# Attention scores on the diagonal's upper neighbour taken in the projection, and one score step less per chunk

## The chip, the core and the metric

The kernel runs on one core of a Trainium2 chip. The metric is the device time of one execution, in microseconds (us). Before the change it is 2828.12 us, the median of three runs (2825.63 to 2830.33).

## What is computed

A transformer layer over `x` of shape (2, 2048, 256): attention with relative positions in 16 heads of 16 columns, layer norm, a mixture of 8 experts of which each token takes 2, and layer norm again. Only the attention matters here:

```python
Q, K, V = (x @ Wq), (x @ Wk), (x @ Wv)          # per head: (B, H, S, 16)
r = _sinusoid_rel_pos(S, dk)                     # (S, 16)
term1 = einsum('bhqd,bhkd->bhqk', Q, K)
term2 = einsum('bhqd,kd->bhqk', Q, r)
term3 = einsum('hd,bhkd->bhk', u, K)[:, :, None, :]
term4 = einsum('hd,kd->hk', v, r)[None, :, None, :]
scores = (term1 + term3 + _rel_shift(term2 + term4)) / sqrt(dk)
attn = softmax(scores)                           # _rel_shift pads one column, reshapes, drops one row
out = einsum('bhqk,bhkd->bqhd', attn, V)
```

`_rel_shift` makes three kinds of scores: keys up to the query use the query's own turned vector, keys from two behind it on use that of the next query, and the single key right behind the query has no position term at all. These single scores, one for each query, are what the change is about.

## The kernel before, in words

**Projection** (`stage_project`). Each of the 2 batches has 4 chunks of 512 tokens, and each chunk two halves of 128 columns (`ht`), so there are 16 steps `st`. In a step PE multiplies Q, swapped Q and K into the PSUM tile `pq` (18 matmuls of 512 columns, L220), and V into `pv` (12 matmuls, L228). Both tiles have two buffers, by `ht`: PE waits at L214 for what the DVE did two steps earlier. DVE makes four products with the rotation table (L299) and the low halves of Q and K (L304, L307); ACT the high halves (L256, L258), V (L261) and the next chunk's `xh` (L243, with DVE's L282); POOL adds the products (L330) and makes low halves (L334). SP stores the tile `stg` to scratch in DRAM (L178, L181, L184) and V (L190). ACT's first operation of a step waits until the stores out of the same half of `stg` have landed (L255).

**Attention** (`stage_attention`). The loop runs over 8 groups of four heads (`it`; seven turns of a hardware loop and a last one behind it), each with 4 chunks of 512 queries: 32 chunks `n`. Queries sit at places shifted by one, so that the three kinds of scores are the three classes LOW, HIGH and SUP of `qop`, one class for keys before a place, one behind it, and SUP for the key at the place itself, on the diagonal of a 128 by 128 block.

Two streams are interleaved on PE. The first finds each query's maximum one chunk ahead: for every head and 128 queries five tiles of `mx_ps` (three banks in turn), four over the other 15 key blocks (L538), and a fifth that holds the diagonal block in the three classes, 3 matmuls of 128 columns (L543). DVE reduces the four (L765), and the fifth with a mask of 384 columns (L769) into `part`; L774 takes the maximum of the five into `nmax`. PE turns it (L596), DVE copies it (L756), and SP sends it into a row of all three classes of `qop` (L486).

The second stream makes the scores. A chunk has `STEPS` = 18 steps: step 0 is the diagonal blocks in class HIGH, step 1 the same in class SUP (both L568, 16 matmuls of 128 columns), steps 2 to 17 one key block each (L560, L563). ACT takes the exponential of each step in two pairs of heads (L709), into `joint` for steps 0 and 1 and into `prob` for the others. POOL cuts the triangle out of step 0 and the diagonal out of step 1 (both L807) and adds the two (L825); in the last four steps it cuts the other triangle and adds (L807, L835). The value products (L575) follow the scores one step behind, one key block a step, in steps 2 to 17, and sum in `acc`; DVE copies it at the chunk's end (L783). How many maximum tiles PE emits behind each part of a step is set by `pace` from the table `WEIGHTS`: 82 slots a chunk, spread over the steps by weight.

## Time and profile before

| | us |
|---|---|
| median of three runs | 2828.12 |
| the profiled execution | 2824.35 |
| its span, first to last instruction | 2822.4 |
| PE, DVE, ACT, POOL busy | 2414.0, 2018.8, 1454.8, 1004.2 |
| projection, PE's first matmul to the last step's L256 | 21.7 to 150.4 |
| maxima ahead of the first chunk | 191.4 to 250.3 |
| the 32 chunks, to the last L783 | 250.3 to 1904.1 |
| norm, routing, experts, combination | 1904.1 to 2822.4 |

A span is what the trace covers; about 2 us of the execution lie outside it. Busy time of PE is modelled, since matmuls overlap: of two matmuls in a row the distance of their starts tells the cost of the first, not its own duration.

### The profile page before, as it was taken

Reading aid. Unit: us, or ns where it says so; the run is one execution under the profiler, and the core shown is the slowest. Engines: PE = TensorE matmul, PEld = TensorE weight load, DVE = VectorE, ACT = ScalarE, POOL = GpSimd, SP = SyncE. Lnnn points to the kernel's source line nnn. Section 1 sums busy time; section 2 is a strip of 40 time slices with the busy share of each in tenths; the row PEclk is TensorE's granted clock in tenths of the full one; section 3 lists DMA queues with packets and bytes.
Section 4 is the critical chain, followed back from the end, with each engine's and each line's share of the span. In section 5 each row is a group of like instructions: output and inputs, shape, how many; then the busy total and the mean of one; then the engine's idle time right before and its main releaser. Section 6 shows DMA issues by size and latency. Waiting matters only on the chain. (4 is left out here: it accounts for less than half of the span.)

```text
span 2822.4 us, 58720 instructions
## 1 busy us (share of the span) xinstructions
PE 2414.0 (86%) x18056; PEld 1255.5 (44%) x18056; DVE 2018.8 (72%) x4416; ACT 1454.8 (52%) x1949; POOL 1004.2 (36%) x1279
## 2 busy tenths in 40 slices
PE   5739999999999999999999999988109999999950
PEld 2313343343433433433433433327108788888840
DVE  4539998998998998998998999926304544454446
ACT  3403666666666666766666766672104444444420
POOL 5613342332432432422423423332371433333026
PEclk9956999999999999999999999998559999999985
DMA  8996011011011011111111111002331211220124
GB/s 218 223 163 239 17 41 42 18 41 41 19 44 36 23 40 36 26 38 36 30 33 36 35 34 29 1 1 67 136 109 67 103 62 67 73 80 30 32 61 142
DMA packets 167838, 180.95 MB, mean 64 GB/s; under 512 B 26392, under 2 KB 150296, under 8 KB 167448
## 3 DMA queue, kind: packets, MB, share of 16 engines
q1 hardware_dynamic: 140360, 116.04, 16.4%
q10 hardware_dynamic: 16896, 29.63, 3.5%
q0 software_dynamic: 10320, 31.99, 3.3%
q8 instruction: 140, 2.29, 0.3%
q14 instruction: 122, 1.00, 0.1%
HBM read 115.32 MB, written 61.87 MB: 63 GB/s over the span
## 5 line engine op out<-in xcount | busy, mean ns | idle before, releaser
L765 DVE TENSOR_REDUCE part<-mx_ps 128x1 f32<-128x512 f32 (+1 forms) x2048 | 1240.6, 651 | 131.9 <-PE mx_ps L538 106.2
L709 ACT ACTIVATE prob<-sc_ps 128x1024 f32<-128x1024 f32 x1024 | 992.0, 1021 | 465.6 <-PE sc_ps L563 275.7
L538 PE MATMUL mx_ps<-kmax,qop 96*128 96x512 f16 (+3 forms) x2400 | 710.8, 349 | 49.8 <-DMA qop<-scratch_qs 45.8
L575 PE MATMUL acc<-prob,vals 128*32 128x512 f32 x4096 | 546.1, 605 | 5.9 <-POOL prob L835 5.9
L538 PEld LDWEIGHTS mx_ps<-kmax,qop 96*128 96x128 f16 x2400 | 209.7, 98 | 593.0 <-DVE part L765 330.7
L807 POOL TENSOR_SCALAR_AFFINE_SELECT prob<-prob 128x256 f32<-128x256 f32 x256 | 103.9, 406 | 1009.9 <-ACT prob L709 1009.9
L1337 PE MATMUL gu<-xh,half 128*128 128x256 f16 (+1 forms) x3744 | 397.4, 259 | 5.8 <-DVE xh L1431 5.8
L563 PE MATMUL sc_ps<-qop,kexp 97*128 97x512 f16 (+3 forms) x1280 | 360.3, 347 | 4.0 <-ACT joint L709 0.8
L1337 PEld LDWEIGHTS gu<-xh,half 128*128 128x128 f16 x3744 | 328.5, 98 | 46.6 <-issue 13.1
L1448 DVE SCALAR_TENSOR_TENSOR hid<-gu,ball,act_out 128x256 f32<-128x256 f32 (+1 forms) x312 | 140.4, 450 | 290.8 <-ACT act_out L1389 289.6
L560 PE MATMUL sc_ps<-qop,kexp 97*128 97x512 f16 (+3 forms) x1152 | 327.9, 348 | 4.6 <-ACT prob L709 4.1
L1389 ACT ACTIVATE act_out<-gu,ball 128x256 f32<-128x256 f32 (+1 forms) x312 | 139.5, 447 | 345.7 <-PE gu L1337 344.7
L769 DVE CUSTOM_DVE_ANT_0 masked<-mx_ps,mask 128x384 f32<-128x384 f32 x512 | 281.7, 550 | 22.6 <-PE mx_ps L543 22.3
L1349 PE MATMUL ye_ps<-half,hh 128*128 128x256 f16 x1632 | 226.1, 273 | 27.5 <-DVE hh L1453 26.6
L709 ACT ACTIVATE joint<-sc_ps 128x1024 f32<-128x1024 f32 x128 | 124.7, 1022 | 166.1 <-PE sc_ps L568 166.0
L835 POOL TENSOR_TENSOR prob<-prob,joint 128x256 f32<-128x256 f32 x256 | 185.4, 724 | 21.3
L1349 PEld LDWEIGHTS ye_ps<-half,hh 128*128 128x128 f16 x1632 | 148.1, 98 | 69.4 <-DVE hh L1453 32.1
L543 PE MATMUL mx_ps<-kmax,qop 96*128 96x128 f16 x1536 | 175.3, 224 | 2.0
L543 PEld LDWEIGHTS mx_ps<-kmax,qop 96*128 96x128 f16 x1536 | 112.7, 99 | 140.0 <-DVE part L765 116.8
L1418 POOL CAST half<-raw 128x256 f16<-128x256 f32 x168 | 61.9, 421 | 314.9 <-PE ye_ps L1349 307.3
L807 POOL TENSOR_SCALAR_AFFINE_SELECT joint<-joint 128x1024 f32<-128x1024 f32 x128 | 137.6, 1095 | 70.3 <-ACT joint L709 69.8
L825 POOL TENSOR_TENSOR joint<-joint 128x1024 f32<-128x1024 f32 x64 | 149.5, 2356 | 0.0
(146 smaller groups left out, 1934.7 us busy)
## 6 DMA issues: line engine op xcount, KB each, us to landing
qop<-scratch_qs SPq DMA_DIRECT2D x480, 64.0 KB, 2.3
raw<-in_w ACTq DMA_DIRECT2D x16, 1024.0 KB, 10.7
scratch_xs<-zero POOLq DMA_DIRECT2D x23, 512.0 KB, 13.2
xin<-scratch_xs SPq DMA_DIRECT2D x41, 256.0 KB, 2.7
scratch_qs<-stg SPq DMA_DIRECT2D x16, 512.0 KB, 6.8
scratch_vs<-vst SPq DMA_DIRECT2D x32, 256.0 KB, 7.6
raw<-in_wg ACTq DMA_DIRECT2D x8, 1024.0 KB, 5.3
scratch_ys<-yout SPq DMA_DIRECT2D x29, 256.0 KB, 2.2
```

The source lines that it names most:

```text
L538: last = nc.tensor.matmul(bank[:, col:col + width], q(cls), kmax[0:NSPLIT, h, run[0] * P:run[0] * P + width], start=True, stop=True, skip_ ...
L543: last = nc.tensor.matmul(bank[:, n * P:(n + 1) * P], q(cls), kmax[0:NSPLIT, h, T * P:(T + 1) * P], start=(n == 0), stop=(n == 2), skip_gr ...
L560: last = nc.tensor.matmul(out[:, 0:split], k(t), q(HIGH, 0, split), start=True, stop=True, skip_group_check=True)
L563: last = nc.tensor.matmul(out[:, split:CH], k(t), q(LOW, split, CH), start=True, stop=True, skip_group_check=True)
L575: last = nc.tensor.matmul(acc[32 * h:32 * h + 32, :], vals[:, key_block(c, step), h, :], prob[:, (2 * step + h // 2) % NP, h % 2, :], star ...
L709: nc.scalar.activation(into, sc_ps[:, pair, :, :], ACT.Exp, scale=SCALE).then_inc(exped, 1)
L765: nc.vector.reduce_max(into, mx_ps[:, pos % NM, 0:width], AX).then_inc(slot_free, 1)
L769: nc.vector.tensor_tensor_reduce(out=masked[:, :], in0=mx_ps[:, pos % NM, 0:3 * P], in1=mask[:, :], scale=1.0, scalar=2 * NEG, op0=ALU.add ...
L807: return nc.gpsimd.affine_select(out=tile, in_=tile, pattern=blocks + [[-sign, P]], compare_op=op, fill=0.0, base=0, channel_multiplier=sign)
L835: nc.gpsimd.tensor_tensor(into, into, high[:, pair, :, cols], ALU.add).then_inc(joined, 1)
L1337: last = nc.tensor.matmul(gu[:, f % 4, n, 0:rows], wh[:, par, n, wp, at:at + P], xh[:, xp, ct, 0:rows], start=(ct == 0 and k == 0), stop=( ...
L1349: last = nc.tensor.matmul(y_ps[:, i, :], hh[:, f, hp, i * P:(i + 1) * P], wh[:, par, 2, wp, f * C:(f + 1) * C], start=(f == 0 and i == 0 a ...
```

## The change

The single scores are computed once, in the projection. For each of its 16 steps DVE multiplies K at a place with Q (plus u, a new copy `qu` that ACT makes) of the place before into `both`, one instruction for the first column and one for the other 511; PE sums over each head's 16 rows with four matmuls against a constant 128 by 8 matrix `heads` (`diagonal`, into the part of `pq` that held K); DVE copies the 32 columns into a tile `sup` that stays in SBUF. PE's wait for `both_ready` stands in front of the next step's matmuls.

In attention the class SUP is gone: its loads into `qop` (15 or 18 DMAs a chunk become 12), its row of the maximum (3 DMAs become 2), its 128 columns of the fifth maximum tile and of the mask, and step 1, so `STEPS` is 17. The value products follow one step behind as before. POOL copies a chunk's single scores into a sixth column of `part`. DVE's maximum goes to f16 and back (`nmax_r`, `nmax`), POOL takes the difference to the single scores (`diff`), ACT its exponential (`lone`, 16 columns), and POOL spreads it over the diagonal (a product of `ident` and `lone`, twice 128x1024) where it had cut it out of step 1. The small steps on POOL stand between its additions to `joint` and the last four steps of a chunk.

```diff
@@ projection @@
+            def diagonal(st, ht):
+                pe.wait_ge(both_ready, st + 1)
+                for t in range(QT):
+                    at = t * (P // DK)
+                    last = nc.tensor.matmul(pq[:, ht, 2, at:at + P // DK], both[:, ht, t * P:(t + 1) * P], heads[:, :],
+                                            start=(t == 0), stop=(t == QT - 1), skip_group_check=True)
+                last.then_inc(sup_ready, 1)
...
                         last.then_inc(v_ready, 1)
+                        diagonal(st, ht)
...
-                        nc.scalar.activation(stg[:, ht, 0, :], pq[:, ht, 0, :], ACT.Identity, bias=bias[:, 0, ht:ht + 1]
+                        nc.scalar.activation(stg[:, ht, 0, :], pq[:, ht, 0, :], ACT.Identity, bias=bias[:, 0, ht:ht + 1])
+                        nc.scalar.activation(qu[:, ht, ch % 2, :], pq[:, ht, 0, :], ACT.Identity, bias=bias[:, 0, ht:ht + 1]
                                              ).then_inc(first_hi, 1)
...
+                        dve.wait_ge(sup_ready, st - 1 + 1)
...
+                        nc.vector.tensor_tensor(both[:, ht, 1:CH], pq[:, ht, 2, 1:CH], qu[:, ht, ch % 2, 0:CH - 1], ALU.mult
+                                                ).then_inc(both_ready, 1)
                         if ht == 0:
                             low_x(b * NCH + (ch + 1), (ch + 1) % 2)
+                        dve.wait_ge(sup_ready, st + 1)
+                        nc.vector.tensor_copy(
+                            ops["sup"][:, bass.ds(b * NQ + 2 * ht, 2), ch].rearrange("p a t h -> p t a h"),
+                            pq[:, ht, 2, 0:QT * (P // DK)].rearrange("p (t a h) -> p t a h", t=QT, a=2)).then_inc(sup_out, 1)
@@ attention @@
-        STEPS = KT + 2
-        PARTS = 2
+        STEPS = KT + 1
+        PARTS = 1
...
-                    for n, cls in enumerate((LOW, HIGH, SUP)):
+                    for n, cls in enumerate((LOW, HIGH)):
...
-                    pe.wait_ge(max_done, n + 2)
+                    pe.wait_ge(rounded, n + 2)
...
+            def exp_lone(n):
+                act.wait_ge(lone_diff, n + 1)
+                act.wait_ge(lone_set, n + 1)
+                nc.scalar.activation(lone[:, :], diff[:, :], ACT.Exp, scale=SCALE).then_inc(lone_exp, 1)
...
-                            out=masked[:, :], in0=mx_ps[:, pos % NM, 0:3 * P], in1=mask[:, :], scale=1.0, scalar=2 * NEG,
+                            out=masked[:, :], in0=mx_ps[:, pos % NM, 0:2 * P], in1=mask[:, first:first + 2 * P], scale=1.0,
...
-                        nc.vector.tensor_reduce(nmax[:, :], part[:, :, :], AX, ALU.max, negate=True).then_inc(max_done, 1)
+                        dve.wait_ge(sup_in, n + 2)
+                        nc.vector.tensor_reduce(nmax_r[:, :], part[:, :, :], AX, ALU.max, negate=True).then_inc(max_done, 1)
+                        dve.wait_ge(max_done, n + 2)
+                        dve.wait_ge(lone_diff, n + 1)
+                        nc.vector.tensor_copy(nmax[:, :], nmax_r[:, :]).then_inc(rounded, 1)
...
+            def lone_maximum(it, c, n):
+                own = sup[:, bass.ds(it, 1), c].rearrange("p a q h -> p h (a q)")
...
+                nc.gpsimd.tensor_copy(part[:, :, 5].rearrange("p (h q) -> p h q", q=QT), own).then_inc(sup_in, 1)
+                pool.wait_ge(rounded, n + 1)
+                pool.wait_ge(lone_exp, n)
...
+                nc.gpsimd.tensor_tensor(square(diff[:, :]), square(nmax[:, :]), own, ALU.add).then_inc(lone_in, 1)
...
+                nc.gpsimd.tensor_scalar(diff[:, :], diff[:, :], -1000.0, None, ALU.max).then_inc(lone_diff, 1)
```

How the instructions stand now, first on PE in the projection, one step and the start of the next. Before:

```order
L215 ISA
L220 MATMUL pq<-xh_a,wh_a 128x512 x18
L228 MATMUL pv<-wh_a,xh_a 128x256 x12
L214 REGISTER_ALU
L215 ISA
```

and now, where `pq<-heads,both_a` are the four matmuls of `diagonal`:

```order
L233 ISA
L239 MATMUL pq<-xh_a,wh_a 128x512 x18
L247 MATMUL pv<-wh_a,xh_a 128x256 x12
L220 MATMUL pq<-heads,both_a 128x8 x4
L232 REGISTER_ALU
L233 ISA
```

The next step's 18 matmuls moved behind the four small ones, and so behind what these wait for. On DVE, from the low halves of a first half's step to the next step's products, before:

```order
L304 SCALAR_TENSOR_TENSOR stg<-pq,bias,stg 128x512 [waits a_stored0]
L307 TENSOR_TENSOR stg<-pq,stg 128x512
L281 REGISTER_ALU
L282 TENSOR_TENSOR xh_a<-xT,xh_a 128x1024 [waits a_x_high]
L294 REGISTER_ALU
L299 SCALAR_TENSOR_TENSOR prod<-pq,bias,rot 128x512 [waits a_pool_done,a_qk_ready]
```

and now:

```order
L330 TENSOR_TENSOR stg<-pq,stg 128x512
L336 TENSOR_TENSOR both_a<-pq,qu 128x1 [waits a_sup_ready]
L338 TENSOR_TENSOR both_a<-pq,qu 128x511
L304 REGISTER_ALU
L305 TENSOR_TENSOR xh_a<-xT,xh_a 128x1024 [waits a_x_high]
L343 ISA [waits a_sup_ready]
L343 COPY sup<-pq 128x4x2x4
L317 REGISTER_ALU
L322 SCALAR_TENSOR_TENSOR prod<-pq,bias,rot 128x512 [waits a_pool_done,a_qk_ready]
```

The product for the single scores comes last of what reads `pq`, and the copy of their sums stands before the next step. On PE at a chunk's start in attention, behind the last value products of the chunk before, before the change:

```order
L568 MATMUL sc_ps<-qop,kexp 128x128 x8
L584 ISA
L538 MATMUL mx_ps<-kmax,qop 128x512
L659 REGISTER_ALU
L568 MATMUL sc_ps<-qop,kexp 128x128 x8
L584 REGISTER_ALU
L538 MATMUL mx_ps<-kmax,qop 128x512
L538 MATMUL mx_ps<-kmax,qop 128x128
L538 MATMUL mx_ps<-kmax,qop 128x384
L659 REGISTER_ALU
L563 MATMUL sc_ps<-qop,kexp 128x512 x2
```

and now:

```order
L603 MATMUL sc_ps<-qop,kexp 128x512 x2
L623 ISA
L578 MATMUL mx_ps<-kmax,qop 128x512
L698 REGISTER_ALU
L603 MATMUL sc_ps<-qop,kexp 128x512 x2
L623 REGISTER_ALU
L578 MATMUL mx_ps<-kmax,qop 128x512
L578 MATMUL mx_ps<-kmax,qop 128x128
L578 MATMUL mx_ps<-kmax,qop 128x384
```

The 16 matmuls of class SUP are gone, and the first whole key block stands where they stood. On POOL, between its additions to `joint` and the first of the last four steps, before:

```order
L825 TENSOR_TENSOR joint<-joint 128x1024 [waits b_kept]
L826 ISA
L831 REGISTER_ALU [waits b_parted]
L807 AFFINE_SELECT prob<-prob 128x2x128 [waits b_exped]
L834 REGISTER_ALU
```

and now:

```order
L898 TENSOR_TENSOR joint<-joint 128x1024 [waits b_kept]
L899 ISA
L869 ISA [waits b_parted,b_max_done]
L869 COPY part<-sup 128x16
L870 REGISTER_ALU
L873 TENSOR_TENSOR diff<-nmax,sup 128x16 [waits b_rounded,b_lone_exp]
L876 TENSOR_SCALAR diff<-diff 128x16 [waits b_lone_in]
L909 REGISTER_ALU
L859 AFFINE_SELECT prob<-prob 128x2x128 [waits b_exped]
```

The three small operations, two of them behind a wait for DVE's maximum, moved in between.

## Rows read from the trace of the kernel before

**Rows 1.** Busy time by stretch: each engine's us (instructions), clock, DMA share, GB/s

```profile
21.70:150.40 128.70, 95.69 (x480) 49.06 (x480) 72.41 (x100) 51.29 (x84) 75.89 (x60) 0.90 0.99 216
...
191.40:250.30 58.90, 53.98 (x174) 15.34 (x175) 58.05 (x127) 0.00 (x0) 15.39 (x29) 0.50 1.03 284
...
304.90:1904.10 1599.20, 1562.16 (x11104) 612.84 (x11102) 1405.28 (x3004) 1077.06 (x1115) 551.11 (x682) 0.99 0.12 31
```

**Rows 2.** One line's instructions (durations ns; first, last start us); then DVE's timeline

```profile
L783 DVE COPY summed<-acc x32: 691/692/692, 304.9 to 1904.1; 128x512 f32<-128x512 f32 x32
...
355.83 0.69 DVE L783 COPY summed<-acc 128x512 f32<-128x512 f32 x1 [0.16 <-PE acc L575]
...
406.74 0.69 DVE L783 COPY summed<-acc 128x512 f32<-128x512 f32 x1 [0.16 <-PE acc L575]
```

**Rows 3.** Groups by line in 304.9 to 1904.1: count, busy us, mean ns, idle

```profile
L765 DVE TENSOR_REDUCE part<-mx_ps 128x1 f32<-128x512 f32 x1425 | 909.5, 684 | 76.2 <-PE mx_ps L538 73.6
...
L765 DVE TENSOR_REDUCE part<-mx_ps 128x1 f32<-128x384 f32 x475 | 262.7, 553 | 31.6 <-PE mx_ps L538 9.3
L769 DVE CUSTOM_DVE_ANT_0 masked<-mx_ps,mask 128x384 f32<-128x384 f32 x475 | 261.3, 550 | 21.6 <-PE mx_ps L543 21.3
...
L825 POOL TENSOR_TENSOR joint<-joint 128x1024 f32<-128x1024 f32 x62 | 144.8, 2356 | 0.0
```

**Rows 4.** Timeline, PE, one regular step: start us, us, line, tiles, shape

```profile
375.94 1.06 PE L575 MATMUL acc<-prob,vals 128*32 128x512 f32 x8
...
378.90 1.07 PE L575 MATMUL acc<-prob,vals 128*32 128x512 f32 x8
```

**Rows 5.** Timeline, PE, from one chunk to the next

```profile
354.70 1.07 PE L575 MATMUL acc<-prob,vals 128*32 128x512 f32 x8
...
355.69 0.62 PE L568 MATMUL sc_ps<-qop,kexp 97*128 97x128 f16 x8
...
356.15 0.38 PE L538 MATMUL mx_ps<-kmax,qop 96*128 96x512 f16 x1
...
358.14 0.60 PE L603 MATMUL mx_ps<-ident,summed 128*128 128x128 f32 x4
...
361.19 1.07 PE L575 MATMUL acc<-prob,vals 128*32 128x512 f32 x8
```

**Rows 6.** Timeline, PE, at the back edge of the loop over quads

```profile
462.27 1.03 PE L568 MATMUL sc_ps<-qop,kexp 97*128 97x128 f16 x8 [4.70 <-issue]
```

**Rows 7.** Timeline, DVE and POOL, behind a chunk's last maximum

```profile
390.20 0.24 DVE L774 TENSOR_REDUCE nmax<-part 128x16 f32<-128x80 f32 x1
...
393.96 0.41 POOL L807 TENSOR_SCALAR_AFFINE_SELECT prob<-prob 128x256 f32<-128x256 f32 x1 [29.53 <-ACT prob L709]
```

**Rows 8.** Timeline, PE and DVE, the maxima ahead of the first chunk

```profile
191.45 1.87 PE L538 MATMUL mx_ps<-kmax,qop 96*128 96x512 f16 x4 [45.77 <-DMA qop<-scratch_qs]
...
247.10 0.55 DVE L769 CUSTOM_DVE_ANT_0 masked<-mx_ps,mask 128x384 f32<-128x384 f32 x1
...
249.83 0.55 DVE L769 CUSTOM_DVE_ANT_0 masked<-mx_ps,mask 128x384 f32<-128x384 f32 x1
```

**Rows 9.** Projection: line L256; waits (us, times, longest); then the timeline

```profile
L256 ACT ACTIVATE stg<-pq,bias x16: 670/687/690, 27.6 to 150.4; 128x512 f16<-128x512 f32 x16
...
ACT stg L256 <- DMA scratch_ks<-stg: 47.3, 14, 7.2
...
27.52 2.73 DVE L299 SCALAR_TENSOR_TENSOR prod<-pq,bias,rot 128x512 f32<-128x512 f32 x4 [6.11 <-PE pq L220]
...
28.22 0.59 ACT L258 ACTIVATE stg<-pq 128x512 f16<-128x512 f32 x1
...
30.83 0.68 DVE L307 TENSOR_TENSOR stg<-pq,stg 128x512 f16<-128x512 f32 x1
...
66.89 5.40 PE L220 MATMUL pq<-xh_a,wh_a 128*128 128x512 f16 x18 [2.86 <-DVE xh_a L282]
...
115.93 4.06 PE L220 MATMUL pq<-xh_a,wh_a 128*128 128x512 f16 x18 [3.51 <-DVE xh_a L282]
```

More of the change, by code:

```diff
@@ L59 @@
 HALVES = ((0, 0), (0, 1), (1, 0))
-LOW, HIGH, SUP = range(3)
+LOW, HIGH = range(2)
 def constants():
@@ L83, in constants @@
     r, s = np.meshgrid(np.arange(P), np.arange(P), indexing="ij")
[L84 to L85 removed]
+    gt, lt, gt0 = ((np.where(m, 0.0, NEG)) for m in (r > s, r < s, (r > s) | (r + s == 0)))
+    mask = np.concatenate([gt, lt, gt0, lt], 1).astype(np.float32)
+    heads = (np.arange(P)[:, None] // DK == np.arange(P // DK)[None, :]).astype(np.float32)
     ident = np.eye(P, dtype=np.float32)
@@ L119, in stage_project @@
         turned = sb("turned", [P, 2, 2, CH], F32)
+        qu = sb("qu", [P, 2, 2, CH], F32)
+        both = sb("both_a", [P, 2, CH], F32)
+        heads = sb("heads", [P, P // DK], F32)
         pq = ctx.enter_context(nc.psum_tensor("pq", [P, 2, 3, CH], F32))
@@ L320, in _ @@
             nc.gpsimd.memset(ops["kexp"][ONE_ROW:ONE_ROW + 1], 1.0).then_inc(ops_set, 1)
-            for c in range(NCH):
-                nc.gpsimd.memset(ops["qop"][0:NSPLIT, c, SUP], 0.0).then_inc(ops_set, 1)
-            pool.wait_ge(ops_set, 1 + NCH)
+            pool.wait_ge(ops_set, 1)
             with pool.Fori(0, B) as b:
@@ L367, in stage_attention @@
         NP = 4
+        PV0 = NP
         kmax = sb("kmax", [P, QUAD, S], F16)
-        kexp, ident, mask, qop = (ops[k] for k in ("kexp", "ident", "mask", "qop"))
+        kexp, ident, mask, qop, sup = (ops[k] for k in ("kexp", "ident", "mask", "qop", "sup"))
         vals = sb("vals", [P, KT, QUAD, 32], F32)
@@ L404, in stage_attention @@
         max_done = sem("b_max_done")
+        sup_in = sem("b_sup_in")
+        rounded = sem("b_rounded")
+        lone_in = sem("b_lone_in")
+        lone_diff = sem("b_lone_diff")
+        lone_exp = sem("b_lone_exp")
+        lone_set = sem("b_lone_set")
         own = sem("b_own")
-        NQDMA = 3 * 6 - 3
-        q_total = [NQDMA + (3 if c == 0 else 0) for c in range(NCH)]
+        q_total = [2 * 6] * NCH
         block = ctx.enter_context(nc.Block())
@@ L565, in score_tile @@
                     else:
-                        cls = HIGH if step == 0 else SUP
                         for n in range(QT):
-                            last = nc.tensor.matmul(out[:, n * P:(n + 1) * P], k(c * QT + n), q(cls, n * P, (n + 1) * P),
+                            last = nc.tensor.matmul(out[:, n * P:(n + 1) * P], k(c * QT + n), q(HIGH, n * P, (n + 1) * P),
                                                     start=(n == 0), stop=(n == QT - 1), skip_group_check=True)
@@ L832, in join @@
                         pool.sem_inc(passed, 1)
-                        keep(into, -1, ALU.is_gt).then_inc(kept, 1)
+                        if c == 0 and k == 0:
+                            nc.gpsimd.affine_select(out=into, in_=into, pattern=[[0, 2], [P, P]], compare_op=ALU.is_ge, fill=0.0,
+                                                    base=0, channel_multiplier=-(P + 1)).then_inc(kept, 1)
+                        else:
+                            keep(into, -1, ALU.is_gt).then_inc(kept, 1)
                         pool.wait_ge(kept, n * KEPT + 4 + 2 * k + pair + 1)
                         nc.gpsimd.tensor_tensor(into, into, high[:, pair, :, cols], ALU.add).then_inc(joined, 1)
-            with pool.Fori(0, NIT) as it:
+            lone_maximum(0, 0, 0)
+            with pool.Fori(0, NIT - 1) as it:
                 for c in range(NCH):
-                    join(c, it * NCH + c)
+                    join(it, c, it * NCH + c, True)
+            for c in range(NCH):
+                join(NIT - 1, c, (NIT - 1) * NCH + c, c < NCH - 1)
             pool.wait_ge(zeros_out, 16 * zeros)
```

114 lines of the change are left out of this document (73 added, 41 removed).

## The prediction, made before the changed kernel had run

> **What bounds the kernel now.** I read the busy time by stretch first [rows 1], since the change touches two stretches that have different limits. In the chunks, 304.9 to 1904.1, PE is busy 1562 us of 1599 at clock 0.99 and DVE 1405, while ACT and POOL have room (1077 and 551). In the projection, 21.7 to 150.4, no engine is: PE 96 of 129 us, DVE 72, but the DMA engines' share is 0.99. The maxima ahead of the first chunk, 191.4 to 250.3, are DVE's: 58.05 us of 58.90, with PE at half clock.
>
> The chunks' rhythm is in DVE's copy of `acc`, one a chunk: the 32 starts lie 1599.2 us apart in all, 51.59 us a chunk, and 50.91 us where no loop edge lies between [rows 2]. Within a chunk the value products of one step start 2.96 us behind those of the step before [rows 4]. 15 such distances are 44.4 us. What is left of 50.9 lies at the chunk's start, 6.49 us from the last value products to the next chunk's first [rows 5]: there are the 16 matmuls of class SUP, a first key block without value products, and the transposes of the output.
>
> In the projection one line tells the rhythm: ACT's L256 starts at 27.6 in the first of the 16 steps and at 150.4 in the last, so 122.8 us for 15 distances, 8.19 us each, and what it waits for is the landing of the stores out of `stg`, 47.3 us in 14 waits [rows 9]. PE and DVE run ahead of it: PE's next step doesn't wait for DVE's present one.
>
> **The change part by part, chunks.** *PE.* Eight of the 128-column matmuls take 0.46 us, from 355.69 to the start of the next at 356.15 [rows 5], so 0.0575 us each. A chunk loses 16 of them as a score step and 16 out of the fifth maximum tiles: 32 x 0.0575 = 1.84 us. The chunk's start may gain a little more, because two steps in a row without value products, where only ACT's exponentials set the pace, become one. Counting PE's content there at the same 0.0575 us for 128 columns (value products 0.99 up to 355.69, SUP 0.92, the scores of two key blocks 0.92 each, ten maximum tiles of 3.6 blocks on average 2.07, the transposes at most 0.6) gives 6.4 us at most, 6.2 if they overlap, so 0.1 to 0.3 of the 6.49 us is waiting. *DVE.* A fifth tile costs 550 ns at 384 columns; 512 columns against 384 of L765 differ by 684 - 553 = 131 ns [rows 3]. So 16 x 0.131 = 2.1 us less on DVE, and against that one small copy behind the maximum and its waits (L774 is 0.24 us [rows 7]; I take 0.4 in all). Both engines lose nearly the same, so neither holds the other back: 1.3 us a chunk if DVE's work were the limit and its waits cost double, 2.2 if all of the 0.3 comes back as well. I take 2.0, near PE's own sum, because PE is the fuller engine. 31 distances: **62 us less** (40 to 68).
>
> The slots don't change that: 82 tiles over 17 steps instead of 18 put 5.1 instead of 4.9 behind a regular step, and the dearer step (0.2 x 0.2 = 0.04 us) is offset by the narrower fifth tile, so I expect the distance of 2.96 to stay and the chunk's start to shrink to about 4.5.
>
> *Loop edges and first chunk.* At the back edge PE stands 4.70 us without a releaser and runs the first SUP matmuls slowly, eight in 1.03 us [rows 6], about twice the 0.46. At the seven edges and in the first chunk the 16 matmuls are thus worth some 0.9 us more. 8 x 0.9, **7 us less** (4 to 10).
>
> *ACT* loses two exponentials of 1024 columns a chunk and gains a 16-column one; it is idle a third of the time and no term. *POOL* gets two products of 128x1024, nearest row the addition at 2356 ns [rows 3], instead of two cuts: less than 4.7 us more, plus three small steps, on an engine that waits 29.53 us before its first cut of the last four steps [rows 7]. That wait is the cover; it would have to be gone entirely before PE's value products wait. What remains is the new chain behind the maximum: nmax, round, POOL, POOL, then the cut. Before, the cut comes 393.96 - 390.20 = 3.8 us behind the maximum [rows 7]. The chain needs 0.24 for the copy back and at most 0.41 for each of the two POOL operations (the cut, a far larger one, takes that), with four handovers like the 0.16 before L783 [rows 2] 1.7 us. It fits. PE's transposition of the maximum stands five tiles later, about 2.5 us, so that fits as well. Priced at nothing.
>
> **Ahead of the chunks.** 21 fifth tiles at 131 ns: the period of 2.73 us [rows 8] shrinks to 2.60, **3 us less** (0 to 4). PE's first maximum waits for a load of `qop` [rows 8]; six of that chunk's 18 loads of 64 KB go, at the 284 GB/s of that stretch [rows 1] 1.4 us. With zero as one end (another load may be last) and 3 as the other: **1.5 us less**. Sum of the gains: 62 + 7 + 3 + 1.5 = **73.5 us** (44 to 85).
>
> **Projection.** Here the change adds a wait. PE's four small matmuls wait for DVE's last product of the same step, and queued behind them on PE stand the 18 matmuls of the next step, for which DVE, ACT and POOL wait. What were two buffers becomes a ring, PE, DVE, PE. One turn of it, from PE's 18th matmul on: DVE's four products start at 27.52, its last subtraction at 30.83 and takes 0.68, so 3.99 us [rows 9]. The new product over 511 columns is of the kind of that subtraction, 0.68, the first column 0.1: 4.8. ACT's additional copy, as L258 0.59 us, starts the third product some 0.1 us late at most when DVE isn't ahead. The four matmuls: nearest row are the four transposes L603 in f32, 0.60 us together [rows 5]. Then 18 matmuls: 4.06 us at full clock. With two handovers of 0.1 (DVE's 0.16 before L783 is the longest [rows 2]) the turn is 4.8 + 0.6 + 4.06 + 0.2 = 9.7 us.
>
> Whether PE runs at full clock is the open point, since in this ring it stands idle between V's matmuls (about 1.4 us behind the 18th) and DVE's end at 4.8, some 3.4 us a step. Two rows bracket that: after 2.86 us of waiting the 18 matmuls took 5.40 us, after 3.51 us they took 4.06 [rows 9]. Mean 4.73, so 10.3 us a step. 15 x 10.3 = 154.5 against 122.8: **32 us more**. Ends: 9.5 gives 20, 12 gives 57. The stores (8.2 us a step) then fit behind the ring and are no second cost. The copy of the sums and the next chunk's `xh` lie on DVE while PE multiplies: nothing.
>
> The Trainium skill, "TensorE: Matmul & The Clock Gate", section "LDWEIGHTS (loading the stationary operand)", says a weight load takes as long as its columns, whatever the rest. By its formula four loads of 128 columns are about 0.43 us (an estimate from the page), and the eight columns that stream behind them nearly free; the ring would be 0.17 us shorter and the projection 3 us cheaper than by the row of L603.
>
> **Sum.** -73.5 + 32 = -41.5. Profiled execution: 2824.35 - 41.5 = 2782.9. The median of the runs lies 3.8 us above that execution, 2828.12 - 41.5 = 2786.6; I say **2787**.
>
> **The rivals.** *A, the ring is hidden.* The stores remain the limit in the projection, as they are now (47.3 us of waits on them, DMA share 0.99). Then only the gains are left: 2828.1 - 73.5 = 2755. Against it stands the sum of the ring, 9.7 us even at full clock, over 8.19. It needs a DVE part that is 1.5 us shorter than its rows. 0.1.
>
> *B, the ring at half clock; ends slower.* If PE's pause in each step lets its clock fall to 1.2 GHz and the 18 matmuls take twice 4.06 and the four twice 0.6, the turn is 4.8 + 0.2 + 8.1 + 1.2 = 14.3 us, 15 x 14.3 = 214.5, 92 us more: 2828.1 - 73.5 + 92 = 2847. It decides from 13.1 us a step on, where 15 turns eat the 73.5. For it: 5.40 us after a pause of 2.86. Against: even there the loss was 1.3 us and not 4, and the clock over the projection is 0.90 [rows 1] with PE's waits in it. The same page, section "What's actually happening", has it that "the default state is throttled, and activity releases the throttle"; by that rule every turn of the ring would start throttled and be released on the way, which is between B and the forecast. The row of 4.06 after 3.51 us speaks against every turn. 0.08.
>
> *C, the chunks gain little.* The change doesn't do what it says on the bound engine: the handover maximum, POOL, ACT becomes late, or DVE's waits on POOL (`sup_in`, `lone_diff`) hold up its tiles and PE's three banks fill. If the chunk loses the 2 us it gained, 62 us are gone and the projection's 32 stay: 2828.1 - 11.5 + 32 = 2849. It starts where the chain behind the maximum exceeds 3.8 us. 0.05.
>
> *D, both costs at their dear ends,* 40 us in the chunks and 57 in the projection: 2828.1 - 51.5 + 57 = 2834; with one at its end and the other in the middle 2809 to 2812.
>
> **How the numbers follow.** Forecast with its own spread, 2765 to 2812: 0.67. A 0.1, B 0.08, C 0.05, D and its neighbourhood 0.1. The range that should hold it 8 times in 10 takes half of A and the nearer part of D: 2756 to 2824. A measurement of this kernel can tell 0.2%, 5.7 us, from no change. Faster by more (under 2822.5): the forecast, A, and near a half of D, 0.84. Slower by more: B, C and a part of D, 0.12. Between: 0.04.
>
> **What would show it.** The copies of `acc` 48.9 us apart instead of 50.9, with regular steps still at 2.96 and 4.5 instead of 6.49 us at the chunk's start. The last of L256's successors near 182 instead of 150.4, with ACT waiting for PE and no more for the stores. POOL's first cut of the last four steps still waiting for ACT. If the copies of `acc` are right and the total is not, the ring is the error: its turn is the distance of two L256. If that distance is near 8.2, A; near 14, B.

## The result, and the profile after

The changed kernel takes 2896.21 us (median of four runs, 2895.78 to 2900.88) against 2827.43 us (2825.63 to 2830.33): ratio 1.0246, 95% interval 1.0228 to 1.0264. It is slower by 2.5%, outside the predicted range; 2787 was wrong by 109 us. The profiled span grew from 2822.4 to 2894.8 us.

The busy time by stretch, over the stretches of [rows 1] (columns as there):

```profile
21.80:212.40 190.60, 138.82 (x590) 73.75 (x591) 81.89 (x143) 60.04 (x98) 78.87 (x60) 0.79 0.73 151
253.30:309.20 55.90, 48.22 (x150) 12.90 (x150) 54.86 (x128) 0.22 (x1) 19.86 (x34) 0.50 1.02 275
364.20:1975.80 1611.60, 1559.21 (x10133) 554.43 (x10131) 1342.15 (x3033) 1021.38 (x1083) 618.91 (x772) 0.99 0.11 27
```

The projection grew from 128.7 to 190.6 us, with the clock down from 0.90 to 0.79 and the DMA share from 0.99 to 0.73: the stores no longer set its pace. The maxima ahead of the first chunk lost 3.0 us, as foreseen. The chunks grew by 12.4 us although DVE is busy 63 us less in them and PE 3 us.

The rhythm lines of both stretches, and what is waited for:

```profile
L277 ACT ACTIVATE stg<-pq,bias x16: 687/687/688, 27.7 to 212.4; 128x512 f16<-128x512 f32 x16
```

```profile
L834 DVE COPY summed<-acc x32: 690/692/692, 364.2 to 1975.8; 128x512 f32<-128x512 f32 x32
```

```profile
POOL diff L873 <- DVE nmax L825: 838.1, 32, 31.8
...
DVE part L810 <- PE mx_ps L578: 223.1, 445, 16.2
...
ACT stg L277 <- PE pq L239: 114.0, 16, 8.8
```

The 15 distances between projection steps take 184.7 us, 12.31 each (before 8.19, [rows 9]), and ACT's first operation now waits for PE, where it waited for stores. 31 chunk distances take 1611.6 us, 51.99 each (before 51.59, [rows 2]). POOL's long wait for the rounded maximum is its ordinary rest: it then has nothing else to do.

**One turn of the ring**, PE, DVE, PE, in the timeline:

```profile
58.37 6.25 PE L239 MATMUL pq<-xh_a,wh_a 128*128 128x512 f16 x18
...
64.46 1.47 PE L247 MATMUL pv<-wh_a,xh_a 128*128 128x256 f16 x12
...
64.66 2.73 DVE L322 SCALAR_TENSOR_TENSOR prod<-pq,bias,rot 128x512 f32<-128x512 f32 x4 [5.81 <-PE pq L239]
...
68.63 0.68 DVE L338 TENSOR_TENSOR both_a<-pq,qu 128x511 f32<-128x511 f32 x1
...
69.36 1.59 PE L220 MATMUL pq<-heads,both_a 128*128 128x8 f32 x8 [3.42 <-DVE both_a L338]
...
70.81 6.85 PE L239 MATMUL pq<-xh_a,wh_a 128*128 128x512 f16 x18
```

DVE's part, 64.66 to 69.31, is 4.65 us (I had 4.8). The granted clock is 0.50 from 58.4 to 62.0, 1.00 from 64.5 on and through the pause, and 0.50 again from 70.8 to 75.0: what stands behind the pause pays for it. The four small matmuls stand as eight records. Over the 15 turns the small ones last 1.06 to 1.88 us, 1.55 in the mean, where I had 0.6; the 18 large ones 5.29 to 6.97, 6.16 in the mean, where I had 4.73.

**The chunk**, PE's value products in the timeline; the first distance is the chunk's start:

```profile
414.54 1.07 PE L614 MATMUL acc<-prob,vals 128*32 128x512 f32 x8
...
418.93 1.07 PE L614 MATMUL acc<-prob,vals 128*32 128x512 f32 x8
...
421.92 1.07 PE L614 MATMUL acc<-prob,vals 128*32 128x512 f32 x8
...
424.90 1.06 PE L614 MATMUL acc<-prob,vals 128*32 128x512 f32 x8
...
428.59 1.07 PE L614 MATMUL acc<-prob,vals 128*32 128x512 f32 x8
...
431.68 1.06 PE L614 MATMUL acc<-prob,vals 128*32 128x512 f32 x8
...
465.99 1.06 PE L614 MATMUL acc<-prob,vals 128*32 128x512 f32 x8
```

The start shrank from 6.49 us [rows 5] to 4.39. But the 15 steps behind it take 465.99 - 418.93 = 47.06 us, 3.14 each (before 44.4, 2.96): most are 3.09, two are 3.7. What VectorE does in one of the 3.09:

```profile
428.60 0.41 DVE L815 CUSTOM_DVE_ANT_0 masked<-mx_ps,mask 128x256 f32<-128x256 f32 x1
428.94 0.08 DVE L815 DVE_READ_ACCUMULATOR2_ANT part<- 128x1 f32 x1
428.94 0.69 DVE L810 TENSOR_REDUCE part<-mx_ps 128x1 f32<-128x512 f32 x1
430.02 1.75 DVE L810 TENSOR_REDUCE part<-mx_ps 128x1 f32<-128x512 f32 x3 [0.39 <-PE mx_ps L578]
```

While PE works on the values from 428.59, about 1.0 us, DVE has only the banks that were filled before: here the cheap masked tile and one wide one. It stands idle 0.4 us until the first tile behind the values lands.

### The profile page after: what moved, and what is told of

It is laid out like the page before. It is cut to its first block and busy times, and to the rows that moved or that the text cites. A ratio compares the mean times of both kernels' runs of the same rounds, so it can differ in the third digit from the quotient of the medians.

```text
span 2894.8 us, 56865 instructions
## 1 busy us (share of the span) xinstructions
PE 2452.9 (85%) x17160; PEld 1220.2 (42%) x17160; DVE 1962.8 (68%) x4498; ACT 1406.5 (49%) x1933; POOL 1070.8 (37%) x1371
## 5 line engine op out<-in xcount | busy, mean ns | idle before, releaser
L810 DVE TENSOR_REDUCE part<-mx_ps 128x1 f32<-128x512 f32 (+1 forms) x2048 | 1231.6, 650 | 224.0 <-PE mx_ps L578 223.1
L578 PE MATMUL mx_ps<-kmax,qop 96*128 96x512 f16 (+3 forms) x2400 | 655.8, 351 | 63.1 <-DMA qop<-scratch_qs 33.0
L578 PEld LDWEIGHTS mx_ps<-kmax,qop 96*128 96x128 f16 x2400 | 187.5, 98 | 707.0 <-DVE part L815 301.2
L603 PE MATMUL sc_ps<-qop,kexp 97*128 97x512 f16 (+3 forms) x1280 | 359.0, 347 | 1.1 <-ACT prob L746 0.8
L873 POOL TENSOR_TENSOR diff<-nmax,sup 128x16 f32<-128x16 f32 x32 | 7.2, 226 | 838.1 <-DVE nmax L825 838.1
L815 DVE CUSTOM_DVE_ANT_0 masked<-mx_ps,mask 128x256 f32<-128x256 f32 x512 | 211.1, 412 | 1.2 <-PE mx_ps L583 1.1
L1503 POOL CAST half<-raw 128x256 f16<-128x256 f32 x168 | 61.9, 420 | 315.5 <-PE ye_ps L1434 307.9
L603 PEld LDWEIGHTS sc_ps<-qop,kexp 97*128 97x128 f16 x1280 | 113.5, 98 | 90.8 <-ACT joint L746 20.3
L583 PE MATMUL mx_ps<-kmax,qop 96*128 96x128 f16 x1024 | 145.6, 224 | 2.0
L859 POOL TENSOR_SCALAR_AFFINE_SELECT prob<-prob 128x256 f32<-128x256 f32 x240 | 97.4, 406 | 133.1 <-ACT prob L746 133.1
L600 PEld LDWEIGHTS sc_ps<-qop,kexp 97*128 97x128 f16 x1152 | 106.9, 99 | 81.5 <-issue 29.8
```

The costliest lines, as they stand in the source:

```text
L578: last = nc.tensor.matmul(bank[:, col:col + width], q(cls), kmax[0:NSPLIT, h, run[0] * P:run[0] * P + width], start=True, stop=True, skip_ ...
L583: last = nc.tensor.matmul(bank[:, n * P:(n + 1) * P], q(cls), kmax[0:NSPLIT, h, T * P:(T + 1) * P], start=(n == 0), stop=(n == 1), skip_gr ...
L600: last = nc.tensor.matmul(out[:, 0:split], k(t), q(HIGH, 0, split), start=True, stop=True, skip_group_check=True)
L603: last = nc.tensor.matmul(out[:, split:CH], k(t), q(LOW, split, CH), start=True, stop=True, skip_group_check=True)
L810: nc.vector.reduce_max(into, mx_ps[:, pos % NM, 0:width], AX).then_inc(slot_free, 1)
L815: nc.vector.tensor_tensor_reduce(out=masked[:, :], in0=mx_ps[:, pos % NM, 0:2 * P], in1=mask[:, first:first + 2 * P], scale=1.0, scalar=2 ...
```

## Experiments

Each row gives the median, the ratio to the kernel before as run beside it, the mean projection step (15 distances of ACT's first operation) and the mean chunk (31 distances of the copies of `acc`), the last two from the profiled execution. Four kernels have the attention of the changed one untouched (changed, one small product, pause filled, small products later), and their chunks lie between 51.78 and 52.10 us, so a difference of 0.3 us a chunk says little. The expectations speak of 51.45 and 49.45 us, which are chunks without a loop's edge.

| kernel | us | ratio (95%) | step | chunk |
|---|---|---|---|---|
| before | 2827.4 | 1 | 8.19 | 51.59 |
| changed | 2896.2 | 1.0246 (1.0228 to 1.0264) | 12.31 | 51.99 |
| one small product | 2884.0 | 1.0191 (1.0159 to 1.0222) | 11.15 | 52.07 |
| pause filled | 2860.0 | 1.0123 (1.0106 to 1.0140) | 9.71 | 52.10 |
| before, ring closed | 2842.7 | 1.0038 (1.0026 to 1.0050) | 9.55 | 51.45 |
| small products later | 2840.3 | 1.0050 (1.0035 to 1.0065) | 8.46 | 51.78 |
| table 6, 14, 8 | 2834.8 | 1.0032 (1.0017 to 1.0046) | 12.31 | 50.10 |
| mask of 384 | 2897.8 | 1.0233 (1.0207 to 1.0260) | 12.41 | 51.94 |
| table and mask of 384 | 2890.1 | 1.0225 (1.0199 to 1.0251) | 12.31 | 51.64 |
| before, table 6, 14, 8 | 2872.3 | 1.0165 (1.0148 to 1.0182) | 8.47 | 52.98 |
| before, table 8, 12, 12 | 2825.6 | 0.9987 (0.9976 to 0.9999) | 8.53 | 51.33 |
| no handover | 2890.7 | 1.0206 (1.0177 to 1.0236) | 12.31 | 51.73 |
| table, and later products | 2781.4 | 0.9851 (0.9830 to 0.9873) | 8.61 | 50.04 |
| the same, table 4, 6, 4 | 2782.1 | 0.9834 (0.9816 to 0.9852) | 8.79 | 49.95 |

The theory: the ring costs some 4 us a projection step, through its order, its small products and the clock behind its pause; the chunk's gain is lost because the table `WEIGHTS` places the tiles badly round the value products. The rivals: VectorE's or TensorE's own work bounds the chunk, or the handover does.

**The ring, opened again.** TensorE issues the small matmuls of a step behind the large ones of the next, and DVE copies their sums one step later (not shown; for it the loops over the two batches are written out on both engines):

```diff
-                        pe.wait_ge(sup_out, st - 1 + 2)
                         for n in range(3):
+                            if n == 2:
+                                pe.wait_ge(sup_out, st - 1 + 2)
...
-                        diagonal(st, ht)
+                        if st:
+                            diagonal(st - 1, 1 - ht)
```

> Changed kernel, only the projection altered: PE issues the four small matmuls of a step behind the next step's big ones, the wait for free K columns stands ahead of the K matmuls only, and DVE copies the sums one step later (loops over the two batches written out on PE and DVE). Same work. Theory 'ring': PE, DVE, PE in turn costs 12.3 us a step where the stores need 8.2; without the ring the distance of ACT's first operations falls to 8.2 to 8.6, some 56 to 62 us less in all, 2835 to 2840. Rival 'added work': the small matmuls, the second copy on ACT and the product on DVE cost what is seen by themselves; then the distance stays above 11 us and the time above 2875.

The step is 8.46 us, near the 8.19 of before: 57.8 us of the 61.9 that the projection had lost are back, in a kernel that does all the added work. So the added work costs 4 us where it is out of the ring (6 and 9 us in the last two kernels of the table, which have the same projection). ACT waits for the stores again, 44.9 us in 14 waits. (The loop that was written out is no rival: where the changed kernel goes from one batch to the next, at 120.74, its large matmuls start 12.62 us after the ones before, and inside a batch up to 12.60.)

**What the small products cost.** One matmul of the four, so that three quarters of the single scores are left out:

```diff
-                for t in range(QT):
+                for t in range(1):
```

> The changed kernel with one of the four small products per projection step in place of four, so the scores over the diagonal are computed for the first row tile of each chunk alone. The changed kernel has 2896.2 us, its projection 184.7 us from the first matmul to the last (12.3 us a step). If the small products are dear because a float32 matmul is worked in two records each (the trace has 8 records in 1.37 to 1.88 us for four), three of four gone take 1.0 to 1.4 us off each of 15 steps, 15 to 21 us: 2875 to 2881, projection near 165 us. If they cost what the prediction gave them (0.6 us for four), 0.45 us a step, 7 us: 2889. If the step's length is that of the clock after the pause (the 18 large matmuls at 5.4 to 6.4 us) and the pause stays at 3.4 us, the large matmuls stay above 5.4 us each step in either case.

The step shrinks by 1.16 us, 17.4 us in all, as the upper theory has it, though the median lies 3 us above its range. Not all of it is theirs: what is left of the small ones takes 0.49 us in the mean where four took 1.55, and the 18 large ones fell from 6.16 to 5.97. A small matmul in the ring is thus some 0.35 us, and my 0.6 for four was wrong.

**The ring alone,** in the kernel before, with no work added:

```diff
-                        pe.wait_ge(dve_done, st - 1 + 2)
+                        pe.wait_ge(dve_done, st + 2)
```

> The kernel before with one wait changed: TensorE begins a projection step when VectorE has finished the step ahead of it, not the one before that. No work is added. The projection's step was 8.19 us (122.8 us for 15). With the order made serial it is 18 matmuls, then VectorE's 4.2 us, with 12 value matmuls (2.86 us) in its shade. With the 18 matmuls at the 4.06 us of the warm steps: 8.7 us a step, + 8 us in all, 2835. If the pause that TensorE now makes (about 1.5 us) brings them to 5.4 us or more, as the changed kernel shows after its pause of 3.4 us: 10 to 11 us a step, +27 to +42 us, 2853 to 2868. The chunks stay at 50.9 us.

The step is 9.55 us, between the two expectations, 20.5 us in all; the whole kernel lost 11 us by the ratio, and its chunks are 0.14 us shorter here, less than equal chunks differ by. The added work alone costs 4 to 9 us (small products later), the ring alone 20.5, both together 61.9: what stands in the ring is dear because it is in the ring. TensorE's large matmuls in that projection's timeline:

```profile
79.82 5.74 PE L220 MATMUL pq<-xh_a,wh_a 128*128 128x512 f16 x18 [2.84 <-DVE stg L307]
...
89.72 4.06 PE L220 MATMUL pq<-xh_a,wh_a 128*128 128x512 f16 x18 [2.84 <-DVE stg L307]
...
97.94 5.74 PE L220 MATMUL pq<-xh_a,wh_a 128*128 128x512 f16 x18 [2.86 <-DVE stg L307]
```

Behind the same pause they take 5.74 us in 12 of 15 steps and 4.06 in three. In the step at 79.8 the granted clock falls to 0.50 (82 to 84 us), in the one at 89.7 it stays at 1.00.

**The pause, filled.** The changed kernel, each step's value matmuls worked three times over, each time afresh:

```diff
-                        for i in range(2):
+                        for i in 3 * (0, 1):
```

> The changed kernel with the 12 value matmuls of each projection step worked three times over (each time afresh, so the result stays), which fills TensorE's pause of 3.4 us between them and VectorE's last product with 2 x 1.47 us of work. The ring's length is not otherwise touched, and TensorE has more work. In the changed kernel's trace the 18 large matmuls take 6.16 us in the mean of 15 steps, against 4.06 us in steps that run at full clock, and the four small products 1.06 to 1.88 us. If the pause is what brings the clock down, the 18 matmuls go back to about 4.1 us and the small ones to 1.1: some 2.5 us less a step, 9.8 to 10.3 us, the projection 147 to 155 in place of 184.7 us and the time 2858 to 2868. If something else makes them slow (their number, the float32 operands, the DMA traffic), the step stays at 12.3 us or grows, 2896 to 2905.

```profile
62.58 1.06 PE L220 MATMUL pq<-heads,both_a 128*128 128x8 f32 x8 [0.81 <-DVE both_a L338]
63.50 4.04 PE L239 MATMUL pq<-xh_a,wh_a 128*128 128x512 f16 x18
67.38 4.09 PE L247 MATMUL pv<-wh_a,xh_a 128*128 128x256 f16 x36
72.34 1.06 PE L220 MATMUL pq<-heads,both_a 128*128 128x8 f32 x8 [0.87 <-DVE both_a L338]
```

and the busy time, first of the changed kernel between 31 and 212 us, then of this one between 31 and 170 us:

```profile
31.00:212.00 181.00, 131.37 (x557) 70.18 (x558) 78.53 (x139) 56.85 (x93) 77.75 (x60) 0.77 0.74 148
...
31.00:170.00 139.00, 126.56 (x889) 87.08 (x886) 78.36 (x138) 55.21 (x93) 72.76 (x58) 1.00 0.90 183
```

With more work for TensorE the kernel is 36 us faster. The granted clock is 1.00 in the stretch where the changed kernel has 0.77, the large matmuls take 4.04 us for 6.16, the small ones 1.06 for 1.55, the step 9.71. Of the pause 0.8 us are left. The pause of 3.4 us thus cost 2.60 us a step, 39 us in all, through the clock.

**The table.** One line of the changed kernel. By the weights a regular step's tiles stand 1.1, 2.5 and 1.4 behind its first pair of heads, its second and its value products, where they stood 1.3, 1.3 and 2.6:

```diff
-                WEIGHTS += 2 * [8 if t < STEPS else 4] + [10 if t <= PARTS else 16 if t < STEPS else 0]
+                WEIGHTS += [8, 8, 16] if t <= PARTS else [6, 14, 8] if t < STEPS else [4, 4, 0]
```

> Changed kernel, only the table of weights that paces the maximum tiles is altered: a regular step gets weights 6, 14, 8 behind its first scores, second scores and value products instead of 8, 8, 16. No work is added or taken away. Theory 'places': in the changed kernel a chunk takes 51.45 us, not the 48.9 its PE work would need, because the tiles now stand so around the value products (1 us in which PE makes no tile) that DVE runs dry in them (0.40 us idle a step) and PE then waits for one of the three banks; a table that puts more tiles ahead of the value products gives some 2 us a chunk back, chunks near 49.3, 60 us less in all, about 2835. Rival 'handover': the new chain maximum, POOL, ACT holds up each chunk; the table changes nothing, 51.4 and 2896, or worse.

The chunk falls from 51.99 to 50.10 us, 58.6 us in 31, with the same instructions in both kernels. The timeline:

```profile
422.12 2.35 DVE L810 TENSOR_REDUCE part<-mx_ps 128x1 f32<-128x512 f32 x4
...
422.44 1.07 PE L614 MATMUL acc<-prob,vals 128*32 128x512 f32 x8
...
424.51 0.42 DVE L815 CUSTOM_DVE_ANT_0 masked<-mx_ps,mask 128x256 f32<-128x256 f32 x1
...
425.01 2.35 DVE L810 TENSOR_REDUCE part<-mx_ps 128x1 f32<-128x512 f32 x4
...
425.33 1.06 PE L614 MATMUL acc<-prob,vals 128*32 128x512 f32 x8
```

At the values' start DVE has just begun a run of wide tiles, which lasts through them, and the cheap one comes behind. Steps are 2.90 us apart, and the 3.7 ones are gone: the 15 take 43.7 us. The chunk's start grew, to 5.73 us, as the table puts 5.7 tiles there for 4.2. A regular step has 5.0 tiles for 5.1 by it; at 0.65 us a tile on DVE (the mean of the lines below) that is under 0.1 us of the 0.19 a step, an estimate, so the places carry the larger part of it.

**What the narrower mask is worth,** under the old table and under the new one: the third block of the mask back, filled with -1e30.

```diff
-    mask = np.concatenate([gt, lt, gt0, lt], 1).astype(np.float32)
+    mask = np.concatenate([gt, lt, never, gt0, lt, never], 1).astype(np.float32)
...
-                            out=masked[:, :], in0=mx_ps[:, pos % NM, 0:2 * P], in1=mask[:, first:first + 2 * P], scale=1.0,
+                            out=masked[:, :], in0=mx_ps[:, pos % NM, 0:3 * P], in1=mask[:, first:first + 3 * P], scale=1.0,
```

> The changed kernel with the masked row maximum at 384 columns again, as in the kernel before (the third block is masked away; 16 instructions a chunk at 0.55 us in place of 0.41). If VectorE bounds the chunk, this gives back 16 x 0.131 = 2.1 us in each of 31 chunks: 2896 + 65 = 2961. If the chunk is set by where the maximum tiles stand round the value products (VectorE idle 0.4 us in each step while TensorE works on the values), the narrow tile's 0.13 us was worth nothing and the time stays at 2890 to 2910, the chunk at 51.4 to 51.8 us.

> The changed kernel with the table [6, 14, 8] (2834.8 us, chunks of 49.45 us) and with the masked maximum at 384 columns again. With the old table that width was worth nothing (2897.8 against 2896.2 us), since VectorE stood idle 0.4 us in each step. With the new table VectorE waits half as long before its maxima (92 us in place of 224 us), so part of the width should now count: 16 x 0.131 = 2.1 us a chunk if VectorE bounds every step, 65 us, 2900; nothing (2835) if TensorE's own 2.9 us a step still bound it. My guess is in between and near the low end, 0.3 to 1 us a chunk: 2844 to 2866.

Under the old table nothing changes, as expected. DVE's two groups (whole program: busy us, mean ns, idle ahead), in the changed kernel:

```profile
L810 DVE TENSOR_REDUCE part<-mx_ps 128x1 f32<-128x512 f32 (+1 forms) x2048 | 1231.6, 650 | 224.0 <-PE mx_ps L578 223.1
...
L815 DVE CUSTOM_DVE_ANT_0 masked<-mx_ps,mask 128x256 f32<-128x256 f32 x512 | 211.1, 412 | 1.2 <-PE mx_ps L583 1.1
```

and with the mask at 384:

```profile
L811 DVE TENSOR_REDUCE part<-mx_ps 128x1 f32<-128x512 f32 (+1 forms) x2048 | 1232.0, 651 | 160.5 <-PE mx_ps L579 159.6
...
L816 DVE CUSTOM_DVE_ANT_0 masked<-mx_ps,mask 128x384 f32<-128x384 f32 x512 | 280.0, 547 | 1.5 <-PE mx_ps L584 1.4
```

68.9 us more work, 63.5 us less waiting. With the new table, and the mask at 256, DVE waits less than half as long ahead of its wide tiles:

```profile
L810 DVE TENSOR_REDUCE part<-mx_ps 128x1 f32<-128x512 f32 (+1 forms) x2048 | 1221.1, 651 | 92.1 <-PE mx_ps L578 70.8
L815 DVE CUSTOM_DVE_ANT_0 masked<-mx_ps,mask 128x256 f32<-128x256 f32 x512 | 216.5, 423 | 32.5 <-PE mx_ps L583 10.7 <-PE mx_ps L578 0.5
```

Under the new table the same widening costs 1.54 us a chunk, 51.64 against 50.10, and the kernel goes from 1.0032 to 1.0225. That is more than I expected (0.3 to 1 us): once the places fit, nearly three quarters of the 2.1 us of DVE's width count.

**Is it the table or the change?** The kernel before with two other tables, [6, 14, 8] and [8, 12, 12]; the edit is the line above, the second with [8, 8, 10] for its first steps.

> Kernel before with the same altered table (6, 14, 8) and nothing else. Asks whether the table's gain is one of the new step pattern or would have been there all along. Theory 'places': before the change PE had full-width tiles in stock around the value products and stood still only 0.1 us a step, so little is to be had, 0 to 0.8 us a chunk, 2805 to 2828. If the old table was simply bad, the same 2 us a chunk come here too, near 2765.

> The kernel before with a third table, [8, 12, 12] for a regular step. The table [6, 14, 8] made the kernel before slower (2872.3 against 2826.2 us), the changed one faster. If each number of steps wants a table of its own and the old one was near the best for 17 steps a chunk, this one moves the kernel before by less than 15 us: 2810 to 2830. If the kernel before had as much to gain by a fitting table as the changed one (2 us a chunk), 2765.

Both of my expectations for the first failed: it is slower by 1.65%. Its steps did not grow (twelve of them take 35.26 us, 2.94 each, and all 15 take 43.7 where they took 44.4), but the chunk's start is 8.63 us where it was 6.49: there are two first steps in this kernel, and each has the new weights for a first step. The second table moves nothing that matters (the kernel before has 18 steps a chunk, not the 17 of my text above). So neither table gains anything in the kernel before, where the changed one had 1.9 us a chunk. That the old table fitted 18 steps best is not shown: [6, 14, 8] with the old weights for the first steps was not run there, and the 0.7 us by which its 15 steps were shorter is open.

**The handover.** Sixth column, GpSimd's two operations on the difference (its part of the edit is not shown), DVE's two waits and ScalarE's exponential left out, so that a constant 0 stands for the single keys' exponentials:

```diff
-                act.wait_ge(lone_diff, n + 1)
-                act.wait_ge(lone_set, n + 1)
-                nc.scalar.activation(lone[:, :], diff[:, :], ACT.Exp, scale=SCALE).then_inc(lone_exp, 1)
...
-                        dve.wait_ge(sup_in, n + 2)
-                        nc.vector.tensor_reduce(nmax_r[:, :], part[:, :, :], AX, ALU.max, negate=True).then_inc(max_done, 1)
+                        nc.vector.tensor_reduce(nmax_r[:, :], part[:, :, 0:5], AX, ALU.max, negate=True).then_inc(max_done, 1)
                         dve.wait_ge(max_done, n + 2)
-                        dve.wait_ge(lone_diff, n + 1)
```

> The changed kernel without the handover of the single scores: GpSimd does not copy them into the sixth column, VectorE reduces five columns and waits for nobody, GpSimd's two operations on the difference and ScalarE's exponential are left out, and the exponential of the single scores is a constant zero. If the handover (maximum, then GpSimd, ScalarE and back) held the chunk, as the third rival had it with about 2 us a chunk, 31 chunks give 62 us back: 2834. If it lies beside other work, only the sixth column and its wait can count, at most 0.2 us a chunk: 2888 to 2898, and the chunk stays at 51.2 to 51.5 us.

0.26 us a chunk, 8 us in all: a little over the bound I gave, no more than equal chunks differ by (0.32 us, above), and far from 62. The handover in the changed kernel's timeline:

```profile
450.78 0.25 DVE L822 TENSOR_REDUCE nmax_r<-part 128x16 f16<-128x96 f32 x1
451.07 0.17 DVE L825 CAST nmax<-nmax_r 128x16 f32<-128x16 f16 x1
451.46 0.23 POOL L873 TENSOR_TENSOR diff<-nmax,sup 128x16 f32<-128x16 f32 x1 [25.76 <-DVE nmax L825]
451.88 0.24 POOL L876 TENSOR_SCALAR diff<-diff 128x16 f32<-128x16 f32 x1 [0.20 <-POOL diff L873]
...
454.07 0.41 POOL L859 TENSOR_SCALAR_AFFINE_SELECT prob<-prob 128x256 f32<-128x256 f32 x1 [1.94 <-ACT prob L746]
```

It ends at 452.1, and POOL then still waits 1.94 us for ACT, as the prediction had it.

**Both repairs together,** the table and the later small products, and the same with [8, 8, 0], [4, 6, 4], [0, 4, 0]:

> The two edits of the other runs together, the table and the small matmuls a step later. Theories 'ring' and 'places' are about different stretches, so their gains add: 2896 less 60 less 60, about 2776, faster than the kernel before by 50. If only one holds, about 2836.

> The changed kernel with the small products one projection step later (as in the version of 2781.4 us) and another table: [8, 8, 0] for the first step, [4, 6, 4] for the regular ones, [0, 4, 0] for the last, so that fewer maximum tiles stand ahead of each value product's scores and the first step takes none behind it. If the places round the value products set the step, this arrangement, which has VectorE fed through every value product as the last one had, gives 2760 to 2790, with the chunk at 48.8 to 49.8 us. If the gain of the table was that of that one arrangement, the chunk falls back to 51.4 us and the time to 2840.

2781.4 us, ratio 0.9851 with an interval that ends at 0.9873: 1.5% faster than the kernel before. The two gains add up (the ratios 1.0032 and 1.0050 lie 0.0214 and 0.0196 below 1.0246, together 0.0410; measured 0.0395). The second table does as well as the first, but it is no independent test: by its weights as many tiles stand behind the value products (1.4), in a regular step (5.0) and at the start (5.7) as by the first, and its regular steps are 2.90 us apart too. It shows that the split between the two pairs of heads, and the order inside the start, matter little.

## Why the prediction was wrong, point by point

Predicted -41.5 us; the medians differ by +68.8, the two profiled spans by +72.4. Of the 114 us between forecast and spans the chunks carry 82 (-69 foreseen with edges and first chunk, +12.4 for the 31 distances and +0.4 ahead of them), the projection 30 (+32 foreseen, +61.9). The maxima ahead of the chunks came out as foreseen: 3.0 us less by their stretch, with 3 forecast. The 1.5 us more for the loads did not come: from the projection's end to the first maximum it is 40.9 us, and was 41.0.

**Chunks: the step that failed is "The slots don't change that".** I counted how many tiles stand behind a step (5.1 for 4.9) and not which ones stand behind which part of it, and expected "the distance of 2.96 to stay". The chunk's start came out as forecast, 4.39 us for 4.5, 2.1 us less. The 15 steps gave it back and more, +2.65 us, because with 17 steps the pattern of 82 tiles falls otherwise against the value products, and three banks let DVE run dry in them. The table's run shows that this is the cause (the same instructions, 58.6 us less, DVE's wait ahead of its wide tiles down from 224.0 to 92.1 us), and the two masks show why my sum was no sum: I took PE's 1.84 us and DVE's 2.1 us as gains because both engines are nearly full, yet DVE's 0.131 us a tile is worth nothing while it waits 0.4 us in each step, and 1.5 us a chunk once it does not. Even with the table the chunk gains 1.5 us, not the 2.2 of term and edges: its order still has one step of 3.3 us and three of 2.96 behind it, which I did not follow further.

**Projection: that the added wait closes a ring was right;** that the DVE part is 4.8 us, that ACT then waits for PE and the stores lie behind it, too. Two terms of the turn were undersized:

- *"The four matmuls: nearest row are the four transposes L603 in f32, 0.60 us together".* Measured 1.55 us. The transposes are four records for four instructions, the small matmuls eight. A row with that count stood in the trace of before: the value products, f32 matmuls too, are "x8" for four instructions, 1.06 us [rows 4]. The Trainium skill's formula from "TensorE: Matmul & The Clock Gate", section "LDWEIGHTS (loading the stationary operand)", gave 0.43 us (an estimate from the page); here the measurement decides, 1.06 us even at a granted clock of 1.00.
- *The large matmuls, "Mean 4.73".* Measured 6.16 in the mean and never below 5.29. I let one row (4.06 us after 3.51 of waiting, [rows 9]) speak against the clock falling in every turn, and averaged two rows that are two different outcomes. They were not all the rows there were. The trace of before has three more such turns here, and a fourth at 132.40 us (6.76 us after 5.20 of waiting):

```profile
51.03 6.49 PE L220 MATMUL pq<-xh_a,wh_a 128*128 128x512 f16 x18 [6.65 <-DVE xh_a L282]
...
84.07 5.35 PE L220 MATMUL pq<-xh_a,wh_a 128*128 128x512 f16 x18 [5.27 <-DVE xh_a L282]
...
100.17 5.74 PE L220 MATMUL pq<-xh_a,wh_a 128*128 128x512 f16 x18 [4.25 <-DVE xh_a L282]
```

Of six turns (the kernel's first step aside) behind a wait of 2.86 us or more, five were slow, 5.95 us in their mean, and the one that I weighed against them was the exception. Rival B had the mechanism and too high a price (8.1 us, half clock throughout).

The Trainium skill's sentence in "TensorE: Matmul & The Clock Gate", section "What's actually happening", that the throttled state is the default and activity releases it, would by the prediction's reading have put every turn between 4.06 and 8.1 us. The changed kernel's 15 turns agree (5.29 to 6.97); three of the 15 in the kernel before with its ring closed, at 4.06, do not.

With 1.55 and 6.16 in place of 0.6 and 4.73 the turn is 12.7 us by my sum, and 12.31 in the trace: DVE's part was 0.15 shorter, and each group of matmuls gives way to the next about 0.15 before its recorded end (69.36 to 70.81 for 1.59).

**The rivals.** A, the ring hidden: no, it sets the step. B, half clock: its clock came in part, its price did not, and its 2847 is still 49 us short. C, the chunks gain little: its outcome came, its mechanism did not, as leaving the handover out gave no more than 0.26 us a chunk. Its time of 2849 was the nearest of all, for the wrong reason. GpSimd's spread costs 3.75 us for two and lies in its rest.

**My range** treated the chunk term (40 to 68) as bounded by work, and only rival C, at 0.05, had the work go and the time stay. The ring's dear end, 12 us, was below the 12.31 that came.

## What to carry to other kernels

Where an order by hand or a table spreads work over steps, changing the number of steps changes the order: look at what each engine has in its buffers while another is busy with its longest piece, and tune the table again before judging the change. An engine's work is worth its time only where it does not wait a moment later in each period. A result that is needed late should be fetched one step late: with four small matmuls in front of the next step's large ones the projection's added work cost 62 us, with the same four behind them 4 to 9. And where a trace has several rows for what a term depends on, take them all.

## What the runs showed of the hardware

- Working TensorE more made the changed kernel faster: filling a recurring pause of 3.4 us, down to 0.8, brought the granted clock of the stretch from 0.77 to 1.00 and 18 matmuls from 6.16 to 4.04 us.
- Behind one and the same pause, 2.84 to 2.86 us, 18 matmuls took 5.74 us in 12 steps and 4.06 in three. A single such row tells nothing of the next.
- Four f32 matmuls of 128x128 by 128x8 are eight records and take 1.06 us at a granted clock of 1.00 and up to 1.88 at the lower one, far from nothing for 32 columns of output.
